# Filter taps transformed in two steps, one axis each, the second by four row groups of 32

## The diff under test

The taps are transformed on one axis, and then on the other. First axis: 17 matmuls of 128 x 128 for a quarter (6 chunks of three, `first_axis`), with weights that stay on the chip; ScalarE copies their results to `rows`, where each group of 32 partitions holds the 18 values that one frequency needs. Second axis: eight times a quarter (an octet of two blocks) and for each part, four matmuls with a depth of 32 partitions and 256 columns, one for each row group, each into a bank of its own (`second_axis`); frequency 64 is done in two halves. The accumulator `ab` was two tiles of two banks, one block each; it is one tile of four banks, one octet. The first axis of quarter q + 2 is put between the works of step q. The table loads are gone; four early tiles now share the memory of `stage`, and `ratio` is written over `straight` and `crossed`.

```diff
@@ -43,15 +43,21 @@
     n = np.arange(L, dtype=f64)
     tau = 2 * np.pi
 
-    p = np.repeat(np.arange(1, 9), 8).astype(f64)
-    q = np.tile(np.arange(1, 9), 8).astype(f64)
-    edge = [(a, b) for a in range(9) for b in range(9) if a == 0 or b == 0]
-    taps = np.zeros((65, FW + 1, 2, L))
+    p, q = np.repeat(np.arange(1, 9), 8), np.tile(np.arange(1, 9), 8)
+    taps_q = np.zeros((65, 17, L // 32, 32))
     for fw in range(FW + 1):
-        ang = tau * (np.outer(p, n) + (q * fw)[:, None]) / L
-        taps[:64, fw, 0], taps[:64, fw, 1] = np.cos(ang), -np.sin(ang)
-        e = sum(np.exp(-1j * tau * (n * a + fw * b) / L) for a, b in edge)
-        taps[64, fw, 0], taps[64, fw, 1] = e.real, e.imag
+        blk, r = (2 * (fw // 8) + fw % 2, fw % 8 // 2) if fw < FW else (16, 0)
+        for k in range(64):
+            turn = np.exp(-1j * tau * q[k] * fw / L)
+            taps_q[k, blk, r, 2 * p[k]:2 * p[k] + 2] = turn.real, turn.imag
+        first_row = np.exp(-1j * tau * np.arange(9) * fw / L).sum()
+        taps_q[64, blk, r, 0:2] = first_row.real, first_row.imag
+        taps_q[64, blk, r, 2:18:2] = 1.0
+    taps_p = np.zeros((L // 32, 32, 2, L))
+    for a in range(9):
+        c, d = np.cos(tau * n * a / L), np.sin(tau * n * a / L)
+        taps_p[:, 2 * a, 0], taps_p[:, 2 * a, 1] = c, -d
+        taps_p[:, 2 * a + 1, 0], taps_p[:, 2 * a + 1, 1] = d, c
 
     ang = tau * np.outer(n, n) / L
...
@@ -138,37 +144,38 @@
 
 
     QUARTERS, PAIRS = 8, 64
-    BLOCKS = [list(range(4 * n, 4 * n + 4)) for n in range(15)] + [[60, 61], [62, 63], [FW]]
-    NB = len(BLOCKS)
+    NB, OCTETS, CHUNKS = 18, 9, 6
+    CHUNK_AT = {5: 0, 6: 1, 12: 2, 13: 3, 14: 4, 17: 5}
     KB, PIECES = L // 8, 8
...
-        ab = [ps(f"ab{k}", [128, 4, 2, 2, PAIRS]) for k in range(2)]
...
+        ab = ps("ab", [128, 8, 2, 2, PAIRS])
...
+        def width(blk):
+            return 4 if blk < 16 else 1
+
+        def kept(blk):
+            return slice(0, PAIRS if blk < 16 else PAIRS // 2)
+
+        def of_ab(blk, part, which):
+
+            h = blk % 2
+            columns = slice(0, PAIRS) if blk < 16 else slice(PAIRS // 2 * h, PAIRS // 2 * (h + 1))
+            return ab[:, 4 * h:4 * h + width(blk), part, which, columns]
...
                 for blk in range(NB):
-                    sp.wait_ge(ab_ready, q * NB + blk - 1)
-                    table_load(sp, blk)
+                    if blk not in (0, 1, 10):
+                        sp.wait_ge(ab_ready, q * OCTETS + blk // 2)
...
-        def transform_taps(q, blk):
-
-            n = q * NB + blk
-            nc.tensor.wait_ge(table_in[blk % 2], 16 * (q * (NB // 2) + blk // 2 + 1))
+        def first_axis(q, c):
+
+            n = q * CHUNKS + c
             if not (isinstance(q, int) and n < 2):
-                nc.tensor.wait_ge(prod_ready, n - 1)
-            for k in range(len(BLOCKS[blk])):
-                for part in range(2):
-                    mm = nc.tensor.matmul(ab[blk % 2][:, k, part], table[:, blk % 2, k, part],
-                                          taps_ab[:, q], start=True, stop=True)
+                nc.tensor.wait_ge(rows_ready, n - 1)
+            blocks = range(3 * c, min(3 * c + 3, 17))
+            for b in blocks:
+                mm = nc.tensor.matmul(mid[c % 2][:, b - 3 * c], taps_q[:, b], taps_ab[:, q], start=True, stop=True)
+            mm.then_inc(chunk_ready, 1)
+
+        def second_axis(q, octet):
+
+            nc.tensor.wait_ge(rows_ready, q * CHUNKS + (2 * octet + 1) // 3 + 1)
+            if not (isinstance(q, int) and q == 0 and octet == 0):
+                nc.tensor.wait_ge(prod_ready, q * NB + 2 * octet)
+            for part in range(2):
+                if octet < 8:
+                    for r in range(4):
+                        mm = nc.tensor.matmul(ab[:, 2 * r:2 * r + 2, part], taps_p[32 * r:32 * r + 32, part],
+                                              rows[32 * r:32 * r + 32, 2 * octet:2 * octet + 2], start=True, stop=True)
+                else:
+                    for h in range(2):
+                        at = slice(PAIRS // 2 * h, PAIRS // 2 * (h + 1))
+                        mm = nc.tensor.matmul(ab[:, 4 * h, part, :, at], taps_p[0:32, part], rows[0:32, 16, :, at],
+                                              start=True, stop=True)
             mm.then_inc(ab_ready, 1)
...
-        for n in range(5):
-            SLOT_UNITS[12 + n] = range(16 + 3 * n, 19 + 3 * n if n < 4 else 32)
+        for n, at in enumerate((16, 18, 20, 23, 26, 29)):
+            SLOT_UNITS[12 + n] = range(at, (18, 20, 23, 26, 29, 32)[n])
 
...
 
                 if blk == 1:
                     pe.wait_ge(spec_ready, q + 1)
+                if blk == 8 and chunks:
+                    pe.wait_ge(rows_ready, CHUNKS * (q + 2) + 2)
                 for g in LAG_GROUPS[blk]:
                     to_lags(q, k, g)
                 for u in SLOT_UNITS[blk]:
                     to_slots(q, u)
-
-            def step(q, k):
+                if blk in CHUNK_AT and chunks:
+                    pe.wait_ge(lags_low, q * 16 + (8 if blk < 8 else 16))
+                    first_axis(q + 2, CHUNK_AT[blk])
+
+            def step(q, k, chunks):
                 for blk in range(NB):
-                    transform_taps(q + 1, blk)
-                    turn_back(q, k, blk)
-
+                    if blk % 2 == 0:
+                        second_axis(q + 1, blk // 2)
+                    if blk == 0:
+                        pe.wait_ge(rows_ready, CHUNKS * (q + 2))
+                    turn_back(q, k, blk, chunks)
+
+            for c in range(CHUNKS):
+                first_axis(0, c)
             for blk in range(NB):
-                transform_taps(0, blk)
+                if blk % 2 == 0:
+                    second_axis(0, blk // 2)
+                if blk in CHUNK_AT:
+                    first_axis(1, CHUNK_AT[blk])
             pe.wait_ge(consts_in, 32)
             pe.wait_ge(respread_split, 2)
-            step(0, 0)
-            with pe.Fori(1, QUARTERS // 2) as p:
-                step(2 * p - 1, 1)
-                step(2 * p, 0)
+            step(0, 0, True)
+            with pe.Fori(1, QUARTERS // 2 - 1) as p:
+                step(2 * p - 1, 1, True)
+                step(2 * p, 0, True)
+            step(QUARTERS - 3, 1, True)
+            step(QUARTERS - 2, 0, False)
             for blk in range(NB):
-                turn_back(QUARTERS - 1, 1, blk)
...
 
-                n, f, s = q * NB + blk, len(BLOCKS[blk]), blk % 2
-                act.wait_ge(ab_ready, n + 1)
+                n, f, s, at = q * NB + blk, width(blk), blk % 2, kept(blk)
+                act.wait_ge(ab_ready, q * OCTETS + blk // 2 + 1)
                 if not (isinstance(q, int) and n < 2):
                     act.wait_ge(prod_ready, n - 1)
                     act.wait_ge(mag_ready, n - 1)
-                nc.scalar.activation(den[:, s, 0:f], ab[s][:, 0:f, :, 0], ACT.Copy)
-                nc.scalar.activation(sq[:, s, 0:f], ab[s][:, 0:f, :, 0], ACT.Square).then_inc(den_ready, 1)
+                nc.scalar.activation(den[:, s, 0:f, :, at], of_ab(blk, slice(0, 2), 0), ACT.Copy)
+                nc.scalar.activation(sq[:, s, 0:f, :, at], of_ab(blk, slice(0, 2), 0), ACT.Square).then_inc(den_ready, 1)
+
+            def rows_out(q, c):
+                n = min(3, 17 - 3 * c)
+                act.wait_ge(chunk_ready, q * CHUNKS + c + 1)
+                nc.scalar.activation(rows[:, 3 * c:3 * c + n].rearrange("p b a n -> p b (a n)"), mid[c % 2][:, 0:n],
+                                     ACT.Copy).then_inc(rows_ready, 1)
...
-            def step(q):
+            def step(q, chunks):
                 for blk in range(NB):
-                    split_den(q + 1, blk)
+                    if blk % 2 == 0:
+                        split_den(q + 1, blk)
+                        split_den(q + 1, blk + 1)
                     for g in LAG_GROUPS[blk]:
                         lags_out(q, g)
                     for u in SLOT_UNITS[blk]:
                         slots_out(q, u)
-
-            act.wait_ge(consts_in, 32)
-            split_high(nc.scalar, respread[:, 0], respread_raw[:]).then_inc(respread_split, 1)
+                    if blk in CHUNK_AT and chunks:
+                        rows_out(q + 2, CHUNK_AT[blk])
...
+            def products(q, blk):
+                n, f, s, at = q * NB + blk, width(blk), blk % 2, kept(blk)
                 dve.wait_ge(den_ready, n + 1)
                 if not (isinstance(q, int) and n < 2):
                     dve.wait_ge(quot_ready, n - 1)
-                nc.vector.tensor_tensor(straight[:, s, 0:f], ab[s][:, 0:f, :, 1], den[:, s, 0:f], ALU.mult)
-                nc.vector.tensor_tensor(crossed[:, s, 0:f, 0], ab[s][:, 0:f, 1, 1], den[:, s, 0:f, 0], ALU.mult)
-                nc.vector.tensor_tensor(crossed[:, s, 0:f, 1], ab[s][:, 0:f, 0, 1], den[:, s, 0:f, 1],
```

(124 more changed lines are left out.)

## The program it belongs to

```python
a = jnp.pad(denumerator, ((0, 0), (0, 0), (1, 0), (1, 0)), constant_values=1.0)
b = jnp.pad(numerators, ((0, 0), (0, 0), (0, 0), (1, 0), (1, 0)), constant_values=0.0)
H_truncated = jnp.fft.rfft2(b, s=(l1, l2)) / jnp.fft.rfft2(a, s=(l1, l2))
h_truncated = jnp.fft.irfft2(H_truncated, s=(l1, l2))
H = jnp.fft.rfft2(h_truncated, s=(2 * l1, 2 * l2))
H_full = h0 + H[0]
```

## The kernel as it stood

| what | value |
|---|---|
| time, median of 3 runs | 3887.09 us |
| the profiled execution: time, span | 3887.99 us, 3886.2 us |
| mean granted clock of TensorE | 0.955 |
| TensorE (PE) busy in the span | 3490.1 us, 90% |
| VectorE (DVE), ScalarE (ACT), GpSimd (POOL) busy | 1512.4, 1775.5, 1534.4 us |
| from 110 to 730 us: PE, DVE, ACT, POOL busy | 594.05, 392.00, 306.03, 393.06 us of 620 |

### Its profile

How to read it: one execution, slowest core, us unless ns; L and a number is a source line. 1 busy time by engine, 2 the same in 40 slices (tenths; PEclk the granted TensorE clock), 3 DMA queues, 4 the chain that set the end, 5 groups by cost and what they waited for, 6 DMA issues and landing times. The chain is left out here.

```text
span 3886.2 us, 94591 instructions
## 1 busy us (share of the span) xinstructions
PE 3490.1 (90%) x40648; PEld 2924.7 (75%) x40648; DVE 1512.4 (39%) x1831; ACT 1775.5 (46%) x1815; POOL 1534.4 (39%) x1130
## 2 busy tenths in 40 slices
PE   8999999958999769999798989999989896599997
PEld 8999989828999757777487766777568773399996
DVE  7666666431111133444544453343454344401111
ACT  2445545425655235555443435555444340355551
POOL 6666666306666113434143003433235000166560
PEclk9999999979999989999899989999999998799998
DMA  2344444478777541221122442122121435677775
GB/s 68 113 141 141 141 137 138 147 194 202 185 184 180 125 146 65 86 87 43 51 101 70 119 117 86 46 84 86 44 65 65 108 86 100 145 200 182 184 183 145
DMA packets 278455, 465.55 MB, mean 120 GB/s; under 512 B 36186, under 2 KB 115300, under 8 KB 276716
## 3 DMA queue, kind: packets, MB, share of 16 engines
q1 hardware_dynamic: 266332, 439.43, 41.1%
q10 hardware_dynamic: 11792, 21.12, 1.5%
HBM read 343.03 MB, written 114.29 MB: 118 GB/s over the span
## 5 line engine op out<-in xcount | busy, mean ns | idle before, releaser
L675 PE MATMUL c_acc<-c_shifted,c_filt 128*32 128x192 f32 (+8 forms) x16384 | 578.1, 295 | 68.6 <-DVE c_filt L739 52.0
L675 PEld LDWEIGHTS c_acc<-c_shifted,c_filt 128*32 128x32 f32 x16384 | 563.8, 167 | 79.7 <-issue 76.1
L706 POOL TENSOR_TENSOR c_filt<-c_filt 64x2048 f32<-64x2048 f32 x64 | 357.8, 5591 | 600.1 <-DMA c_filt<-filters_dram 600.1
L242 PE MATMUL f_ab<-f_taps_ab,f_table 65*128 (+1 forms) x2080 | 299.6, 305 | 18.2 <-DMA f_table<-const_taps 7.4
L242 PEld LDWEIGHTS f_ab<-f_taps_ab,f_table 65*128 65x128 f32 x2080 | 280.6, 216 | 31.4 <-issue 22.5
L1327 POOL TENSOR_TENSOR v_normed<-store,rstds 128x512 f32<-128x512 f32 x64 | 164.0, 2581 | 274.4 <-ACT v_affine L1346 181.2
L1176 POOL TENSOR_TENSOR sums<-sums,store 128x512 f32<-128x512 f32 x64 | 176.7, 2761 | 230.8 <-DVE store L1119 230.8
L760 ACT ACTIVATE c_filt<-c_filt 64x1024 f32<-64x1024 f32 (+2 forms) x128 | 247.1, 1930 | 43.5 <-DMA c_filt<-filters_dram 35.2
L761 ACT ACTIVATE c_filt<-c_filt 64x1024 f32<-64x1024 f32 (+2 forms) x128 | 253.4, 1980 | 0.0
L721 DVE TENSOR_TENSOR c_both<-c_acc,c_odd 128x256 f32<-128x256 f32 x64 | 31.1, 486 | 570.8 <-ACT c_odd L766 570.8
L132 PE MATMUL q_acc_q<-xn,q_w_q 128*128 128x512 f32 x512 | 204.9, 400 | 39.1 <-DVE xn L127 39.1
(11 more groups left out here) (185 smaller groups left out, 8570.4 us busy)
## 6 DMA issues: line engine op xcount, KB each, us to landing
c_shifted<-spectrum_dram SPq DMA_DIRECT2D x256, 270.0 KB, 4.1
filters_dram<-f_stage SPq DMA_DIRECT2D x128, 512.0 KB, 4.1
c_filt<-filters_dram SPq DMA_DIRECT2D x256, 256.0 KB, 4.9
raw_weights<-in_L_conv_Wk SPq DMA_DIRECT2D x16, 2048.0 KB, 8.5
raw_weights<-in_L_conv_Wv SPq DMA_DIRECT2D x16, 2048.0 KB, 8.6
o_raw<-in_L_conv_Wout SPq DMA_DIRECT2D x128, 256.0 KB, 3.7
f_table<-const_taps SPq DMA_DIRECT2D x120, 260.0 KB
raw_weights<-in_L_conv_Wq SPq DMA_DIRECT2D x15, 2048.0 KB, 8.6
```

Of the source, the lines that this page charges most:

```text
L242: mm = nc.tensor.matmul(ab[blk % 2][:, k, part], table[:, blk % 2, k, part], taps_ab[:, q], start=True, stop=True)
L675: mm = nc.tensor.matmul(acc[k % 2][phase][32 * s:32 * s + 32, 0:B, LAGS * kb:HALF], filt[:, k, phase, :, :, 4 * kb + s].rearrange("p j c - ...
L706: nc.gpsimd.tensor_tensor(filt[0:64, k, SUM], filt[0:64, k, EVEN], filt[0:64, k, ODD], ALU.add).then_inc(filt_summed, 1)
```

## Expected

The prediction took TensorE to bound the filter stage, the only stage that changes. From 3887 us it took 84 us for seven steps and added 7 us for the first quarter: 3810 us, range 3765 to 3865.

## Measured

The kernel needs nearly the same time, 0.45% less.

| what | before | after |
|---|---|---|
| median of 10 runs | 3886.22 us | 3869.49 us |
| ratio of after to before | | 0.9955, 95% interval 0.9941 to 0.9969 |
| span of the profiled execution | 3886.2 us | 3864.4 us |
| mean granted clock of TensorE | 0.955 | 0.948 |

The account below looks back on a forecast made before the run.

Parts of the forecast that it names:

- the 12 us of the forecast: Filter-stage loop: each step gets 12 us shorter, 84 us over seven steps.
- the 80 us of the forecast: Filter-stage loop: a step goes from 92 to 70 us by TensorE's work, then to 80 us with waits.
- Before the change TensorE bounds the filter stage, and a step takes 92.2 us: Filter stage before the change: TensorE is the limit, waiting only 11.1 us of 570; a step takes 92.2 us.
- The four row groups run side by side: Second axis: 128 records a step take 8 us if four row groups overlap, 32 us one after another.
- the prediction's 0.25 us for a record by itself: Second axis: a matmul of 256 columns, twice the columns of the old records, takes about 0.25 us.
- Had they run one after another: Rival, second axis: row groups do not overlap, TensorE has 2 us more a step; near 3960 us; slower 0.11.
- 22 us less for TensorE in a step: Filter-stage step: 34 us of old records go, 4.5 us first axis and 8 us second axis come.
- 10 us of waits come back: Filter-stage step: of TensorE's 22 us saving, 10 us return as waits on other engines and the accumulator.
- GpSimd's load as pace: Last third of a step: GpSimd, about 62 us a step, sets the pace where TensorE has only slot work.
- The accumulator one octet deep: Filter-stage step: the next second axis waits for the products of both blocks; part of the 10 us of waits.
- ScalarE's evacuations in a row: Filter-stage step: four evacuations of 0.6 us hold up lag and slot units; part of the 10 us of waits.
- The first quarter gets 7 us longer: First quarter, already paced by GpSimd: the octet's round trip and two-stage start add some 7 us.

## Review

### Why the prediction was wrong

**The main cause of the outcome.** The transform got lighter by 19 us a step (one quarter transformed while the one before is taken back, 91.9 us long before the change), and the step got 4.2 us shorter, not the 12 us of the forecast. The largest cause that the runs show is the order that the change gave VectorE. An octet's two blocks share one accumulator tile, and VectorE was told to do the products of both before any lag subtraction, and each reciprocal after the subtractions of its block. The second products need a buffer that GpSimd frees late, so VectorE idles, the subtractions behind them are late, both lag accumulators stay full and TensorE stops. That chain is read from the trace; that the order is a cause is shown by two pairs of runs. With VectorE's order alone put back to block by block, the kernel took 0.9839 of the time before instead of 0.9955, and a step 82.2 instead of 87.7 us; and with three quarters of VectorE's reciprocal left out in both orders, a step took 86.2 us by octets and 76.1 us block by block. So the order is worth 5.5 us of each of seven steps, of the 7.7 us by which a step (87.7 us) missed the 80 us of the forecast, and 10.0 us where VectorE has less to do. Which of the two moves does it, the second products or the reciprocals, was not separated; but with the reciprocals cut to a quarter, GpSimd's waits for them fell from 91.4 us in 570 to 33.9 us in 596, and a step in the change's order still got only 1.5 us shorter.

**Before the change TensorE bounds the filter stage, and a step takes 92.2 us.** Right; between equal marks it is 91.9 us, of which TensorE idled 3.7 us.

**The four row groups run side by side.** Right. A record of 256 columns came every 73 ns, and every 139 ns with two groups at a time, 1.9 times as long; the prediction's 0.25 us for a record by itself was an estimate, and against it four groups gain 3.4 times. The Trainium skill, "TensorE: Matmul & The Clock Gate", section "Measured speedup vs the span model", has 3.07 times for four row tiles with 512 columns. No run here has one row group alone, so that figure is not tested by this case. Had they run one after another, the prediction's own terms (2 us more work and 10 us of waits in each of seven steps, 7 us in the first quarter) give 3978 us, and not the 3960 us that it names.

**22 us less for TensorE in a step.** Too large; this is the step that failed, and the term that was mis-sized. TensorE's busy time fell by 14.9 us only, and these 7 us are nearly all of the 7.7 us by which a step missed. (With VectorE's order put back, its busy time a step fell by another 2.1 us and its idle time by 3.4 us: the order has a share in this term and in the waits.) By the records the saving is 19 us (the old 34 against 9.3 for the second axis, 4.9 for the first and 1.1 for frequency 64, which the sum left out); the rest was lost as the other records got longer. The prediction had no term for the clock, and the clock goes with it: the same 6070 or so records took 533.9, 513.6, 498.8 and 489.0 us at a mean clock of 0.87, 0.94, 0.96 and 0.98, in the run in which ScalarE's copy alone freed a lag accumulator, in the change, with VectorE's order put back, and with that and most of the reciprocal left out. Before the change it was 0.97. The clock falls after idle gaps: after one of 2.84 us the next 4 us ran at 0.61 of full clock and held 48 records, the 4 us behind them 68. A saving that leaves holes in TensorE's work is paid in part by a lower clock. With two row groups at a time, and so fewer holes, the clock was 0.99, and TensorE did, by its records, 8.5 us more of work a step in the time of the run with four groups and VectorE's order put back.

**10 us of waits come back.** The size was near, by luck: TensorE's idle time grew by 10.6 us a step, but not for the reasons given. GpSimd's load as pace: with 13 us a step less on GpSimd, a step got 1.0 us shorter. The accumulator one octet deep: TensorE waited 4.4 us for it in 570 (with VectorE's order put back it was over 13 us, so this wait was hidden behind the other). ScalarE's evacuations in a row: 16.0 us in 570 ahead of the slots, where the kernel before had 9.7 us, so a small part. What was overlooked is that VectorE's order had changed: the diff put both products ahead of the lag subtractions and the reciprocals behind them, and 61.2 us of the waits in 570 us end at a lag subtraction, where the kernel before had none. With 14.9 less and 10.6 more, a step gained 4.2 us, not 12: 29.7 us in seven instead of 84.

**The first quarter gets 7 us longer.** The direction was right, the size was half: 13.8 us. The start in two stages alone takes 7.5 us: the second axis begins at 21.9 us, the old transform began at 14.4 us. Without lag work an octet then took 8.10 us, where GpSimd is busy for 6.89. Put back to block by block on VectorE it took 7.62 us, and with two accumulators in turn and ScalarE block by block too, GpSimd was busy all the time, so the order on VectorE costs 0.48 us an octet here and those two together about 0.7 us. The difference of the profiled spans is 21.8 us, 17.7 of them before the next stage begins; where the other 4 us come from stays open.

**What stays open.** The order does not account for all that the step fell short of TensorE's savings: with it put back, TensorE still idles 10.9 us a step, where it idled 3.7 us before the change. In 570 us of that run it waited 37.4 us for lag subtractions, 16.2 us for ScalarE's evacuation of the slots and 13.3 us for the accumulator. Leaving out most of the reciprocal then brought a step to 76.1 us, so VectorE's load is the next limit; how much of the rest is ScalarE's and how much the accumulator's was not separated, and GpSimd's load was cut only in the change's order. A third buffer for the products, which would take the wait for the quotient away and leave the order alone, was not run either.

### What to carry to other kernels

When an engine is relieved, look at what its partners do in order: every operation that was put ahead of one that frees a buffer of the relieved engine can stop it, and a step may get no shorter though no engine is full. A wait that the trace names shows where a late engine is met, not why it is late: with TensorE's wait for the subtractions at the lag matmuls taken away (in a run that made them dearer, too) it idled just as long at the next barrier (102.3 us against 100.3), in longer pieces. And cut another engine's load in both orders before you call it the limit: the same 18 us taken off VectorE were worth 1.5 us a step in one order and 6.0 us in the other.

### What the runs showed of the hardware

- The same idle time cost more in long pieces, in this pair. With 100.3 us idle in gaps of up to 2.9 us at the lag matmuls, 6071 matmul records took 513.6 us at a mean clock of 0.94; in the run in which ScalarE's copy alone freed a lag accumulator, with 102.3 us idle in gaps of up to 7.5 us, they took 533.9 us at 0.87.
- A subtraction of 128 x 512 on VectorE that reads both inputs from SBUF was dearer in a run with GpSimd busy beside it than the one that reads one of them from PSUM: 932 ns in the mean against 681, as these two groups (130 to 700 us) of the run in which it reads the copy and of the kernel after show:

```profile
L133 DVE TENSOR_TENSOR f_lags<-f_lags 128x512 fp32r<-128x512 f32 x100 | 89.4, 932 | 2.5 <-ACT f_lags L129 2.5
```
```profile
L133 DVE TENSOR_TENSOR f_lags<-f_mid,f_lags 128x512 fp32r<-128x512 f32 x104 | 68.5, 681 | 43.7 <-ACT f_lags L129 43.5
```

  The dearer mean is not the price of reading SBUF as such: the shortest of these subtractions took 621 ns and the longest 1240, against 624 and 694 where one input comes from PSUM. GpSimd's quotients rose with it, one of the two from 739 to 852 ns, the other from 740 to 796. The Trainium skill, "SBUF — State Buffer", section "Who interferes with whom", says that a VectorE instruction with two inputs in SBUF contends with a GpSimd instruction that reads SBUF; the two means agree with that.
- With half of the row groups in use a record of 256 columns took 139 ns, with all four 73 ns, so going from two row groups to four nearly halved the time for f32 matmuls that are only 32 deep.
